# Pairing the placing copies and the slot loads of an attention-and-experts layer, and moving a multiplication to VectorE

## The chip, the cores and the metric

One Trainium2 chip, of which the program uses one core. A core has TensorE (PE; its weight loads are listed apart, as PEld), VectorE (DVE), ScalarE (ACT), GpSimd (POOL) and SyncE (SP), which here only starts transfers. Transfers are carried by 16 DMA engines. The metric is the device time of one execution in microseconds (us); smaller is better.

## What is computed

The reference, cut to what matters. Batch 8, 256 tokens, width 128, 16 heads of 8, 8 experts of which each token uses one:

```python
xn = _layernorm(x)
# attention
q   = heads(xn @ W_q)
lat = layernorm(xn @ W_dkv) * ln_gamma + ln_beta        # 32 wide
k, v = heads(lat @ W_uk), heads(lat @ W_uv)
q, k = apply_rope(q), apply_rope(k)
scores = where(causal, q @ k.T / sqrt(8), -inf)
attention = (softmax(scores) @ v) @ W_o
# experts
logits = xn @ Wr + br
idx, gate = argmax(logits), max(softmax(logits))
expert = (gelu(xn @ W1[idx] + b1[idx]) @ W2[idx] + b2[idx]) * gate
return x + attention + expert
```

## The kernel before

The 2048 tokens are 16 tiles of 128 rows. The program has one instruction list for each engine, with semaphores between them; each list runs in order, so an instruction that waits holds all that stands behind it on its engine. The parts, in order of time:

**Normalisation and routing** (0 to about 38 us). The rows are normalised, every token's expert and its slot are worked out, and GpSimd scatters the rows by 16 indirect transfers (L444) into `xs_dram`, 23 slot tiles of 128 rows sorted by expert.

**Splitting and placing.** Queries (`q` = 0) and keys (`q` = 1) are made in four chunks of 512 tokens. VectorE turns them (`turn`, rotary embedding), and each result in float32 is split into three bfloat16 parts: ScalarE writes the first and the second part (`first_parts` L530, `second_parts` L534), VectorE the remainders (`leave_first` L747, `third_parts` L751). The parts go from `part` into `stk`, where the heads lie as the score matmuls need them; six of the pieces make one stacked operand. This is done by 12 transfers for each chunk and each of the two (L295, 96 in all, 64 KB each, 64 rows of 1 KB), all started by SyncE. ScalarE may not overwrite `part` before the chunk ahead is placed (`placed`, the wait in front of L530). SyncE's list has the chunks in order, with the first four weight loads `load_w1` and the first two slot loads (L313) in between; the placing of chunk 3 stands behind these two slot loads and ahead of the loop over slots.

**The slot loop.** For each of 23 slot tiles: the tile's rows are loaded (`xs<-xs_dram`, L313, 64 KB), turned over on TensorE (`rows_T`, L1033) and copied by ScalarE (L563), multiplied by the expert's first weights (`first_half`, L1041), passed through Gelu by ScalarE (L570), multiplied by the second weights (`second_half`, L1051), and VectorE adds the bias into `y_sb` (`finish_y`, L784). SyncE stores the result (`store_y`, L317) and loads the weights of a later tile (`load_w1`: it reads the expert's number into a register, L320, then loads 322 KB, L321). TensorE's order in iteration t is `rows_T(t + 2)`, `first_half(t + 1)`, `second_half(t)`. From tile 11 on each iteration also has score matmuls of the first attention units between the two halves (`rest_of_queries`, `first_alone`), whose row maxima VectorE reads.

**The attention loop.** 32 units (8 batches of 4 groups of 4 heads). For unit s TensorE makes the scores, ScalarE takes their exponentials (L614), GpSimd sets the masked half to zero (`mask_unit`, L462, two instructions), and TensorE weighs the values in the next iteration (`weigh_values`, L1010). After each batch ScalarE copies the unscaled results and their sums; the sums go to DRAM and back, inverted by VectorE in between (`invert_sums`), and land spread over the partitions (`load_inverses`). GpSimd multiplies by them (`normalise`, L477), in the first unit of every batch from the third on, right after two gathers of expert results (`gather_results`, L454) that it starts in that same unit; then TensorE projects (`project`, L1019, in the third unit), and VectorE adds everything up.

The loop of SyncE's list over the slot tiles, before:

```python
for t in range(SLOT_TILES):
    if t + 2 < SLOT_TILES:
        sp.wait_ge(xsT_done, t + 1)
        load_slots(t + 2)
    store_y(t)                     # waits for the result of tile t
    if t + 4 < SLOT_TILES:
        load_w1(t + 4)
```

## Time and profile before

| | |
|---|---|
| device time, median of 3 runs | 436.33 us (432.06 to 437.87) |
| the profiled execution: its own time | 430.27 us |
| the profiled execution: span, first to last instruction | 428.5 us |
| busy: PE, DVE, ACT, POOL | 233.0, 143.1, 114.9, 98.1 us |
| mean granted clock of TensorE | 0.707 of 2.4 GHz |
| chain that ended last, by engine | PE 35%, SP's queue 20%, DMA 14%, POOL 12%, issue 8%, DVE 5%, ACT 3% |

The profile is of one execution. Its chain of waits goes back from the last instruction, at each step to what released it; the timeline lists instructions in order of time with the idle time ahead of each and its releaser; a table of stretches gives busy times, granted clock and DMA share. "SPq" and "POOLq" are the lists of SyncE and GpSimd when they start transfers. Times in rows are microseconds from the start of the span.

### The profile page before, as it was taken

How to read it: one execution, taken by the hardware profiler on the slowest of the kernel's cores; microseconds unless marked ns; L12 is line 12 of the kernel's file. 1: busy time of each engine (PE TensorE's matmuls, PEld its weight loads, DVE VectorE, ACT ScalarE, POOL GpSimd, SP SyncE). 2: the span in 40 equal slices, each digit the busy share in tenths (PEclk: the TensorE clock that was granted, in tenths of full speed). 3: DMA queues.
4: the chain of work that ended last, by engine and by line, in shares of the span. 5: the costliest groups of instructions: out<-in, count | busy, mean ns of one | idle time of the engine just before them, and what ended most of it. 6: DMA issues, size and time to landing. Idle time of an engine off the chain costs nothing.

```text
span 428.5 us, 5061 instructions
## 1 busy us (share of the span) xinstructions
PE 233.0 (54%) x1744; PEld 153.2 (36%) x1744; DVE 143.1 (33%) x305; ACT 114.9 (27%) x226; POOL 98.1 (23%) x172
## 2 busy tenths in 40 slices
PE   1849533001334533553455555557788679779663
PEld 1824111001334533543334344445444344344432
DVE  5486450520000000000101110112667586776404
ACT  2214111122111211121111111111566454355540
POOL 3027720000000000000000000000366773674663
PEclk9975856555556566565556565656999999889869
DMA  8902664445221112111211111110001110011011
GB/s 245 251 24 64 148 186 103 100 105 86 39 74 55 45 49 80 43 45 53 68 49 45 45 44 43 43 45 18 22 11 30 29 30 29 28 31 34 22 41 38
DMA packets 29488, 27.21 MB, mean 63 GB/s; under 512 B 4820, under 2 KB 24404, under 8 KB 29460
## 3 DMA queue, kind: packets, MB, share of 16 engines
q1 hardware_dynamic: 27384, 24.26, 21.7%
q0 software_dynamic: 1024, 2.10, 1.8%
q10 hardware_dynamic: 1056, 0.52, 0.4%
q8 instruction: 15, 0.25, 0.2%
q14 instruction: 9, 0.07, 0.1%
HBM read 15.11 MB, written 5.23 MB: 47 GB/s over the span
## 4 chain that ended last, share of the span: by engine, by line
PE 35%; SPq 20%; DMA 14%; POOL 12%; issue 8%; DVE 5%; ACT 3%; POOLq 0%
SPq L295 14%; DMA xs<-xs_dram 13%; PE bank L1051 9%; PE wide L1041 9%; POOL probs_all L462 6%; POOL xn L454 4%; ACT probs_all L614 3%; SPq L320 3%; PE bank L918 2%; PE wide L1033 2%; SPq L321 2%; PE bank L1010 2%; PE bank L1019 2%; POOL rot L477 2%; PE bank L860 2%
## 5 line engine op out<-in xcount | busy, mean ns | idle before, releaser
L462 POOL TENSOR_SCALAR_AFFINE_SELECT probs_all<-probs_all 128x512 f32<-128x512 f32 x64 | 39.0, 632 | 288.8 <-ACT probs_all L614 288.6
L1033 PE MATMUL wide<-ident,xs 128*128 128x128 f32 x23 | 10.7, 465 | 130.6 <-DMA xs<-xs_dram 129.3
L784 DVE TENSOR_TENSOR y_sb<-bank,w 128x128 f32<-128x128 f32 x23 | 6.7, 291 | 189.7 <-PE bank L1051 189.7
L614 ACT ACTIVATE probs_all<-wide 128x1536 f32<-128x1536 f32 x32 | 46.4, 1450 | 51.5 <-PE wide L950 51.4
L1033 PEld LDWEIGHTS wide<-ident,xs 128*128 128x128 f32 x23 | 4.1, 180 | 138.1 <-DMA xs<-xs_dram 94.1
L765 DVE TENSOR_REDUCE mx<-bank 128x2 f32<-128x512 f32 x64 | 41.2, 685 | 24.1 <-PE bank L929 23.6
L1051 PE MATMUL bank<-w,xnT 128*128 x184 | 42.3, 405 | 3.1 <-ACT xnT L570 2.5
L1041 PE MATMUL wide<-xsT,w 128*128 128x128 f32 x184 | 43.5, 417 | 0.0
L563 ACT ACTIVATE xsT<-wide 128x128 f32<-128x128 f32 x23 | 6.4, 276 | 136.9 <-PE wide L1033 136.9
L1010 PE MATMUL bank<-probs_all,v_all_pads 128*32 128x128 f32 (+1 forms) x512 | 29.3, 347 | 22.3 <-POOL probs_all L462 22.0
L1041 PEld LDWEIGHTS wide<-xsT,w 128*128 128x128 f32 x184 | 40.8, 325 | 0.2 <-issue 0.2
L1051 PEld LDWEIGHTS bank<-w,xnT 128*128 128x128 f32 x184 | 38.5, 308 | 6.8 <-issue 6.8
L570 ACT ACTIVATE xnT<-wide,w 128x128 f32<-128x128 f32 x92 | 26.2, 368 | 34.5 <-PE wide L1041 34.5
L918 PE MATMUL bank<-causal_neg,ident_b 128*128 128x256 bf16 (+1 forms) x96 | 28.3, 353 | 1.7 <-ACT probs_all L614 0.9
L1010 PEld LDWEIGHTS bank<-probs_all,v_all_pads 128*32 128x32 f32 x512 | 14.4, 112 | 32.2 <-POOL probs_all L462 25.6
L770 DVE TENSOR_REDUCE mx<-bank 128x4 f32<-128x512 f32 x32 | 21.8, 681 | 0.4 <-PE bank L941 0.3
L875 PE MATMUL bank<-latT,w_more 32*128 32x512 f32 x16 | 13.1, 965 | 13.2 <-DVE rot L739 12.5
L941 PE MATMUL bank<-stk 48*128 48x128 bf16 x128 | 19.4, 236 | 0.3
L444 POOL DMA_INDIRECT xs_dram<-xn,slot x16 | 16.2, 1014 | 12.3 <-DVE slot L722 7.7
L950 PE MATMUL wide<-stk 50*128 50x128 bf16 x128 | 18.2, 224 | 0.9 <-ACT probs_all L614 0.7
L530 ACT ACTIVATE part<-rot 128x512 bf16<-128x512 f32 x8 | 5.0, 627 | 46.2 <-DMA stk<-part 40.9
L747 DVE TENSOR_TENSOR rot<-rot,part 128x512 f32<-128x512 f32 x8 | 5.5, 692 | 34.4 <-ACT part L530 34.4
(128 smaller groups left out, 302.1 us busy)
## 6 DMA issues: line engine op xcount, KB each, us to landing
w<-in_W1b SPq DMA_DIRECT2D x23, 322.0 KB, 2.9
stk<-part SPq DMA_DIRECT2D x96, 64.0 KB
xs<-xs_dram SPq DMA_DIRECT2D x23, 64.0 KB, 2.6
ys_dram<-y_sb SPq DMA_DIRECT2D x23, 64.0 KB, 1.5
xs_dram<-probs_all SPq DMA_DIRECT2D x5, 256.0 KB, 7.0
out_rows<-o_sb SPq DMA_DIRECT2D x8, 128.0 KB, 1.9
rot<-inv_dram SPq DMA_DIRECT2D x28, 32.0 KB
x_sb<-in_x ACTq DMA_DIRECT2D x2, 256.0 KB, 4.6
```

Source lines behind the costliest of these rows:

```text
L295: sp.dma_start(stk[r:r + HD, q, :, chunk * CT:(chunk + 1) * CT], src[64 * c:64 * (c + 1), :]).then_inc(placed[q], 16)
L462: pool.affine_select(out=rows, in_=rows, compare_op=ALU.is_ge, fill=0.0, base=0, pattern=[[0, G], [1, P]], channel_multiplier=-1).then_inc ...
L570: ins = nc.scalar.activation(hidT[t % 2][:, c * P:(c + 1) * P], p_pre[t % 2][:, c * P:(c + 1) * P], ACT.Gelu, bias=w1[t % 4][:, F + c:F + ...
L614: nc.scalar.activation(probs[s % 2], p_st[:, :], ACT.Exp, scale=float(HD) ** -0.5).then_inc(exp_done, 1)
L765: v.tensor_reduce(mx[:, pp, 1, c, uu, :], bk.rearrange("p (a n) -> p a n", n=S), AX.X, ALU.max).then_inc(sm_read, 1)
L770: v.tensor_reduce(mx[:, pp, 0, :, uu, :], p_a.rearrange("p (c a n) -> p c a n", c=2, a=2), AX.X, ALU.max).then_inc(sm_read, 1)
L918: mm(bk, ident_b[:, :], causal_neg[:, :].unsqueeze(1).to_broadcast([P, bk.shape[1], P]), start=True, stop=False, skip_group_check=True)
L941: return mm(p_a[:, to:to + P], queries(u, c, a, 0, P, ROWS), keys(u, c, a, 0, ROWS), start=False, stop=(c == 1 and a == 1), skip_group_che ...
L1010: ins = mm(p_o[32 * h:32 * h + 32, q + S - n:q + S], v_pad[g][:, (t * G + h) * VW:(t * G + h + 1) * VW], probs[s % 2][:, lo + k * n:lo + ( ...
L1033: tr(p_xsT[:, 0:P], xs[t % 2][:, :], ident[:, :]).then_inc(xsT_done, 1)
L1041: ins = mm(p_pre[t % 2][:, c * P:(c + 1) * P], w1[t % 4][:, c * P:(c + 1) * P], xsT[t % 2][:, :], start=True, stop=True)
L1051: ins = mm(p_y[:, 0:D], hidT[t % 2][:, c * P:(c + 1) * P], w2[:, bass.ds(e * (FC * D) + c * D, D)], start=(c == 0), stop=(c == FC - 1))
```

## The change

Five edits:

- `part` holds two chunks, so a placing transfer carries two: 48 transfers of 128 KB (64 rows of 2 KB) take the place of 96 of 64 KB. The first half (chunks 0 and 1) is started by SyncE, behind the first four weight loads and ahead of the first slot loads; the second half (chunks 2 and 3) by GpSimd, ahead of its values and masks. Each half has its own semaphore. ScalarE waits for a placed half only at chunk 2. TensorE waits for the second half only where unit 16 needs it.
- Chunk 3 is split inside the slot loop: its turning and its parts stand behind the first four results on VectorE and behind the first Gelus on ScalarE.
- `xs` and `y_sb` hold two slot tiles; one load and one store move two tiles. SyncE's loop is rewritten with that.
- `normalise` goes from GpSimd to VectorE; GpSimd starts one gather in every second unit instead of two in every fourth, and ScalarE scales two units later.
- ScalarE runs a one-column Gelu while it waits early on, which loads that function's table there.

The core of the diff:

```diff
+        def place_part(engine, q, half, n, ready):
+
+            engine.wait_ge(ready[q], 2 * half + 2)
+            for k, which in enumerate((Q_PARTS, K_PARTS)[q]):
+                if which == n + 1:
+                    for c in range(2):
+                        r = 64 * c + k * HD
+                        engine.dma_start(stk[r:r + HD, q, :, half * 2 * CT:(half + 1) * 2 * CT],
+                                         part[q][n][64 * c:64 * (c + 1), :]).then_inc(placed[half][q], 16)
...
+            def load_slots(i):
+
+                k = min(2, SLOT_TILES - 2 * i)
+                sp.dma_start(xs[i % 2][:, 0:k, :], slot_rows(xs_dram, i, k)).then_inc(xs_loaded[i % 2], 16)
+
+            def store_y(i):
+                k = min(2, SLOT_TILES - 2 * i)
+                sp.wait_ge(y_copied, 2 * i + k)
+                sp.dma_start(slot_rows(ys_dram, i, k), y_sb[i % 2][:, 0:k, :]).then_inc(y_stored[i % 2], 16)
...
-            place_item(1, 0)
-            place_item(0, 0)
             sp.wait_ge(s_expert, 1)
             for t in range(4):
                 load_w1(t)
-            for chunk in (1, 2):
-                place_item(1, chunk)
-                place_item(0, chunk)
+            for q in (1, 0):
+                for n, ready in enumerate((first_part, second_part, third_part)):
+                    place_part(sp, q, 0, n, ready)
             sp.wait_ge(s_scat, 16 * TILES)
             load_slots(0)
             load_slots(1)
-            place_item(1, 3)
-            place_item(0, 3)
...
             for t in range(SLOT_TILES):
-                if t + 2 < SLOT_TILES:
+                i, odd = divmod(t, 2)
+                if odd and t + 3 < SLOT_TILES:
                     sp.wait_ge(xsT_done, t + 1)
-                    load_slots(t + 2)
-                store_y(t)
+                    load_slots(i + 2)
+                if odd or t == SLOT_TILES - 1:
+                    store_y(i)
                 if t + 4 < SLOT_TILES:
+                    sp.wait_ge(y_copied, t + 1)
                     load_w1(t + 4)
...
+            for q in (1, 0):
+                for n, ready in enumerate((first_part, second_part, third_part)):
+                    place_part(pool, q, 1, n, ready)
...
-                if s % 4 == 0:
-                    gather_results(s // 4)
-                if s >= 8 and s % 4 == 0:
-                    normalise(s // 4 - 2)
+                if s % 2 == 0:
+                    gather_results(s // 2)
...
             def first_parts(q, chunk):
                 act.wait_ge(rot_sum[q], chunk + 1)
-                if chunk > 0:
-                    act.wait_ge(placed[q], 16 * 12 * chunk)
+                if chunk == 2:
+                    act.wait_ge(placed[0][q], 16 * 2 * PARTS)
...
+                if g == 0 and n >= 2:
+                    normalise(n - 2)
                 if s + AHEAD + 1 < UNITS:
                     read_rest(s + AHEAD + 1)
```

SyncE's list in the slot loop, one tile before (`xs` the slot rows, `ys_dram` the results, `w` the weights of one expert, `expert` the expert's number):

```order
L313 DMA xs<-xs_dram 128x128 [waits xsT_done]
L317 DMA ys_dram<-y_sb 128x128 [waits y_copied]
L320 TENSOR_LOAD expert
L320 ISA x2
L321 ISA
L321 DMA w_0<-in_W1b 128x644
```

and two tiles in the changed kernel:

```order
L314 TENSOR_LOAD expert [waits y_copied]
L314 ISA x2
L315 ISA
L315 DMA w_2<-in_W1b 128x644
L303 DMA xs<-xs_dram 128x2x128 [waits xsT_done]
L308 DMA ys_dram<-y_sb 128x2x128 [waits y_copied]
L314 TENSOR_LOAD expert [waits y_copied]
L314 ISA x2
L315 ISA
L315 DMA w_3<-in_W1b 128x644
```

Before, a slot load stands behind the wait for each result; now one load for two tiles stands behind the weights of the even tile and ahead of the wait for the odd tile's result.

GpSimd's list around the first unit of a batch, from the third batch on, before (`probs_all` the exponentials, `v_all_pads` the values of a unit, `xn` the gathered expert rows, `rot_1` the inverse sums):

```order
L462 AFFINE_SELECT probs_all<-probs_all 128x4x128 [waits exp_done]
L462 AFFINE_SELECT probs_all<-probs_all 128x512
L471 COPY v_all_pads<-v_all 128x8x8 [waits pv_done]
L454 DMA xn<-ys_dram,slot 128x128 x2
L477 TENSOR_TENSOR rot_0<-sums_of,rot_1 128x512 [waits proj_done,inv_landed]
L462 AFFINE_SELECT probs_all<-probs_all 128x4x128 [waits exp_done]
```

and in the changed kernel, with the unit behind it:

```order
L454 AFFINE_SELECT probs_all<-probs_all 128x4x128 [waits exp_done]
L454 AFFINE_SELECT probs_all<-probs_all 128x512
L463 COPY v_all_pads<-v_all 128x8x8 [waits pv_done]
L446 DMA xn<-ys_dram,slot 128x128
L454 AFFINE_SELECT probs_all<-probs_all 128x4x128 [waits exp_done]
L454 AFFINE_SELECT probs_all<-probs_all 128x512
L463 COPY v_all_pads<-v_all 128x8x8 [waits pv_done]
L468 TENSOR_TENSOR xn<-xn,x_sb 128x256 [waits s_scaled]
```

One gather is left between the two masks, and the multiplication is gone from this list.

VectorE's list at the same place in the changed kernel (`mx` row maxima, `nm` their negation):

```order
L770 TENSOR_REDUCE mx<-bank 128x2x2 [waits a_done]
L776 TENSOR_SCALAR nm<-mx 128x2x8 [waits sm_read]
L778 SCALAR_TENSOR_TENSOR nm<-mx,nm 128x2x8 [waits s_neg]
L829 TENSOR_TENSOR rot_0<-sums_of,rot_1 128x512 [waits inv_landed]
L765 TENSOR_REDUCE mx<-bank 128x2 [waits b_done]
```

The multiplication now stands here, between the negation and the next reading of maxima; before, these two stood next to each other.

## Rows read from the trace of the kernel before

**Rows 1.** The page, part 4: shares of the chain that ended last, by line.

```profile
SPq L295 14%; DMA xs<-xs_dram 13%; PE bank L1051 9%; PE wide L1041 9%; POOL probs_all L462 6%; POOL xn L454 4%; ACT probs_all L614 3%; SPq L320 3%; PE bank L918 2%; PE wide L1033 2%; SPq L321 2%; PE bank L1010 2%; PE bank L1019 2%; POOL rot L477 2%; PE bank L860 2%
```

**Rows 2.** Stretches: length, busy PE, PEld, DVE, ACT, POOL, PEclk, DMA share, GB/s.

```profile
117.00:201.00 84.00, 38.79 (x170) 35.96 (x170) 2.66 (x10) 14.18 (x50) 0.00 (x0) 0.60 0.19 55
201.00:304.00 103.00, 56.21 (x260) 41.93 (x260) 14.66 (x35) 17.36 (x58) 0.00 (x0) 0.60 0.15 43
316.90:328.60 11.70, 10.09 (x144) 4.67 (x144) 8.67 (x18) 7.51 (x10) 7.56 (x15) 1.00 0.09 23
```

**Rows 3.** Timeline, placing: start, us, engine, line, what, idle before and its releaser.

```profile
44.73 0.69 DVE L743 TENSOR_TENSOR rot<-rot,rot 128x512 f32<-128x512 f32 x1
...
50.02 0.63 ACT L530 ACTIVATE part<-rot 128x512 bf16<-128x512 f32 x1 [7.25 <-DMA stk<-part]
```

**Rows 4.** Chain in order of time, end of the placing: start, us, what.

```profile
106.77 0.60 SPq L295
...
107.42 5.39 DMA xs<-xs_dram
```

**Rows 5.** DMA view, 96 to 112 us: packets and their bytes.

```profile
DMA packets 1572, 1.37 MB, mean 85 GB/s; under 512 B 176, under 2 KB 1572, under 8 KB 1572
```

**Rows 6.** Timeline of the slot loop, from the second result to the third.

```profile
125.18 0.29 DVE L784 TENSOR_TENSOR y_sb<-bank,w 128x128 f32<-128x128 f32 x1 [8.25 <-PE bank L1051]
125.50 0.32 SPq L317 DMA_DIRECT2D ys_dram<-y_sb  x1
126.57 0.35 SPq L321 DMA_DIRECT2D w<-in_W1b  x1
126.96 0.43 SPq L313 DMA_DIRECT2D xs<-xs_dram  x1
129.62 0.47 PE L1033 MATMUL wide<-ident,xs 128*128 128x128 f32 x1 [4.48 <-DMA xs<-xs_dram]
129.89 1.92 PE L1041 MATMUL wide<-xsT,w 128*128 128x128 f32 x8
130.13 0.28 ACT L563 ACTIVATE xsT<-wide 128x128 f32<-128x128 f32 x1 [5.52 <-PE wide L1033]
131.84 1.14 ACT L570 ACTIVATE xnT<-wide,w 128x128 f32<-128x128 f32 x4 [1.44 <-PE wide L1041]
133.45 0.29 DVE L784 TENSOR_TENSOR y_sb<-bank,w 128x128 f32<-128x128 f32 x1 [7.98 <-PE bank L1051]
```

**Rows 7.** Timeline, VectorE: the first and the last of the 23 results.

```profile
116.64 0.29 DVE L784 TENSOR_TENSOR y_sb<-bank,w 128x128 f32<-128x128 f32 x1 [20.13 <-PE bank L1051]
...
303.65 0.29 DVE L784 TENSOR_TENSOR y_sb<-bank,w 128x128 f32<-128x128 f32 x1 [0.28 <-PE bank L1051]
```

**Rows 8.** Timeline, slot loop with score matmuls: transposition, result; one fast product.

```profile
215.19 0.47 PE L1033 MATMUL wide<-ident,xs 128*128 128x128 f32 x1 [4.58 <-DMA xs<-xs_dram]
...
221.15 0.29 DVE L784 TENSOR_TENSOR y_sb<-bank,w 128x128 f32<-128x128 f32 x1 [9.02 <-PE bank L1051]
...
228.72 1.16 PE L1051 MATMUL bank<-w,xnT 128*128 x8
```

**Rows 9.** Timeline, attention loop: a unit where GpSimd gathers and multiplies.

```profile
348.51 1.45 ACT L614 ACTIVATE probs_all<-wide 128x1536 f32<-128x1536 f32 x1 [1.02 <-PE wide L950]
...
348.58 1.27 POOL L477 TENSOR_TENSOR rot<-sums_of,rot 128x512 f32<-128x512 f32 x1
...
351.06 1.02 PE L1010 MATMUL bank<-probs_all,v_all_pads 128*32 128x256 f32 x16 [2.57 <-POOL probs_all L462]
...
352.01 2.08 PE L1019 MATMUL bank<-w_o,rot 128*128 128x128 f32 x8
...
356.06 1.45 ACT L614 ACTIVATE probs_all<-wide 128x1536 f32<-128x1536 f32 x1 [4.62 <-PE wide L950]
```

**Rows 10.** Groups by line: busy us and mean ns of one, then idle before.

```profile
L454 POOL DMA_INDIRECT xn<-ys_dram,slot x16 | 15.6, 975 | 3.6 <-issue 2.4
...
L743 DVE TENSOR_TENSOR rot<-rot,rot 128x512 f32<-128x512 f32 x8 | 5.5, 692 | 0.3
```

More of the change, by code:

```diff
@@ L198, in layer_program @@
         third_part = [sem(f"third_part{q}") for q in range(2)]
-        placed = [sem(f"placed{q}") for q in range(2)]
+        placed = [[sem(f"placed{h}{q}") for q in range(2)] for h in range(2)]
         v_done = sem("v_done")
@@ L287, in _, with slot_rows @@
             sp.dma_start(w_o[:, :, :], W_o).then_inc(s_wo, 16)
[L289 to L317 removed]
+            def load_slots(i):
[5 more added lines that the diff above has]
+                sp.dma_start(slot_rows(ys_dram, i, k), y_sb[i % 2][:, 0:k, :]).then_inc(y_stored[i % 2], 16)
+            def slot_rows(ap, i, k):
+                return ap[2 * i * P:(2 * i + k) * P, :].rearrange("(k p) d -> p k d", p=P)
             def load_w1(t):
@@ L450, in _, with gather_results @@
                 pool.memset(pad_columns(g, 2 * HD), 1.0).then_inc(s_pad, 1)
-            def gather_results(b):
-                for j in range(b * TPB, (b + 1) * TPB):
-                    pool.indirect_dma_start(out=acc[:, j, :], out_offset=None, in_=ys_dram,
-                                            in_offset=bass.IndirectOffsetOnAxis(slot[:, j:j + 1], 0)).then_inc(s_gath[b % 4], 16)
+            def gather_results(j):
+                pool.indirect_dma_start(out=acc[:, j, :], out_offset=None, in_=ys_dram,
+                                        in_offset=bass.IndirectOffsetOnAxis(slot[:, j:j + 1], 0)).then_inc(s_gath[j // 2 % 4], 16)
             def mask_unit(s):
@@ L547, in _ @@
             nc.scalar.activation(st[:, 8, :], st[:, 7, :], ACT.Sqrt).then_inc(s_latroot, 1)
+            nc.scalar.activation(lexp[:, 1:2], zeros[:, 0:1], ACT.Gelu)
             act.wait_ge(s_latT, 1)
             nc.scalar.activation(latT[:, :], p_latT[:, :], ACT.Copy).then_inc(s_latTc, 1)
-            for chunk in range(CHUNKS):
+            for chunk in range(CHUNKS - 1):
                 first_parts(1, chunk)
@@ L746, in leave_first @@
                 dve.wait_ge(first_part[q], chunk + 1)
-                v.tensor_tensor(rot[q][1][:, :], rot[q][0][:, :], part[q][0][:, :], ALU.subtract).then_inc(rest[q], 1)
+                to = chunk % 2 * CT
+                v.tensor_tensor(rot[q][1][:, :], rot[q][0][:, :], part[q][0][:, to:to + CT], ALU.subtract).then_inc(rest[q], 1)
             def third_parts(q, chunk):
                 dve.wait_ge(second_part[q], chunk + 1)
-                v.tensor_tensor(part[q][2][:, :], rot[q][1][:, :], part[q][1][:, :], ALU.subtract).then_inc(third_part[q], 1)
-            for chunk in range(CHUNKS):
+                if chunk == 2:
+                    dve.wait_ge(placed[0][q], 16 * 2 * PARTS)
+                to = chunk % 2 * CT
+                v.tensor_tensor(part[q][2][:, to:to + CT], rot[q][1][:, :], part[q][1][:, to:to + CT],
+                                ALU.subtract).then_inc(third_part[q], 1)
+            for chunk in range(CHUNKS - 1):
                 turn(1, chunk)
@@ L781, in finish_y @@
                 dve.wait_ge(y_done, t + 1)
-                if t >= 2:
-                    dve.wait_ge(y_stored[t % 2], 16 * (t // 2))
-                v.tensor_tensor(y_sb[t % 2][:, :], p_y[:, 0:D], w1[t % 4][:, F + FC:W1W], ALU.add).then_inc(y_copied, 1)
+                i, odd = divmod(t, 2)
+                if i >= 2 and not odd:
+                    dve.wait_ge(y_stored[i % 2], 16 * (i // 2))
+                v.tensor_tensor(y_sb[i % 2][:, odd, :], p_y[:, 0:D], w1[t % 4][:, F + FC:W1W], ALU.add).then_inc(y_copied, 1)
+            turn(1, CHUNKS - 1)
             for t in range(SLOT_TILES):
                 finish_y(t)
+                if t == 0:
+                    turn(0, CHUNKS - 1)
+                if t in (1, 2):
+                    leave_first(2 - t, CHUNKS - 1)
+                if t == 3:
+                    third_parts(1, CHUNKS - 1)
+                    third_parts(0, CHUNKS - 1)
                 u, half = divmod(t - (SLOT_TILES - 12), 2)
@@ L1101, in _ @@
                     project(attn)
+                if s + AHEAD + 1 == UNITS // 2:
+                    for q in range(2):
+                        pe.wait_ge(placed[1][q], 16 * 2 * PARTS)
                 if s + AHEAD + 1 < UNITS:
```

70 lines of the change are left out of this document (27 added, 43 removed).

## The prediction

> **What bounds the kernel now.** I read four views. First the page's chain of waits by line: the placing copies (L295) and the slot loads (`xs<-xs_dram`) hold 14% and 13% of the span, more than any line of an engine, and GpSimd's masks and gathers come behind them [rows 1]. So the kernel waits for transfers and for the queue that starts them. Then the table of stretches: in the slot loop without score matmuls TensorE is busy 38.79 of 84.00 us at a mean granted clock of 0.60, ScalarE 14.18, VectorE 2.66, DMA share 0.19; nobody is full [rows 2]. Third the timeline of each part, to find the loop that each part goes round in. Last the page's and the trace's groups, for durations.
>
> The slot loop goes round once per tile. A result is copied at 125.18, SyncE stores it (125.50), reads the expert's number, starts the weights (126.57) and only then the next slot load (126.96); TensorE can turn that tile at 129.62, and the next result is copied at 133.45 [rows 6]: 8.27 us, of which 4.15 lie between the end of a result and the turning, and the rest is work at the low clock. A load that is needed for tile t + 2 is started only after the result of tile t - 1.
>
> The placing is bound by SyncE's list: one start each 0.65 us [rows 4], 96 times, and ScalarE waits for it (7.25 us ahead of the first part of chunk 1 [rows 3]). Behind the last of them the slot load lands 5.39 us after its start [rows 4], so a backlog stands in the DMA engines too: over 96 to 112 us they moved 85 GB/s [rows 5].
>
> In the attention loop six of the 32 units take twice the time of the others. In one, GpSimd multiplies from 348.58, the mask stands behind that, TensorE idles 2.57 us for it, then projects at the low clock (2.08 us), and the next exponential starts 7.55 us after the last [rows 9].
>
> **The change, part by part.** The sum is made against the profiled execution: span 428.5, time 430.27, 1.4% under the median of 436.33.
>
> *Start of the slot loop.* The earliest time of chunk 1's first key part: its rotation ends at 44.73 + 0.69 = 45.42 on VectorE, ScalarE then needs 0.63 for the part; it now does not wait the 7.25 us [rows 3]. So SyncE starts placing at about 46.1; the four weight loads ahead of it are done by then. 24 starts follow. Nothing before shows a transfer of 2 KB rows, so it is bounded: if only the start counts, 0.65 us each [rows 4]; if the bytes count, 131 KB at the 85 GB/s of the backlog [rows 5], 1.54 us each. I take 1.3 (131 KB at the 101 GB/s that one 65.5 KB transfer per 0.65 us makes): the weight and slot loads grow with their bytes, and I know no reason why this one should not. With 1.5 us from the last start to its landing (an estimate, below the 2.66 us of a slot load, which comes from DRAM [rows 6]) the placed half stands at 46.1 + 31.2 + 1.5 = 78.8. ScalarE's first part of chunk 2 waits for exactly that, and the slot loop stands behind it on ScalarE: two parts (0.63 each) and the remainder on VectorE (0.69) [rows 3, 10], then turning 0.47, two copies 0.28, first half 1.92, Gelu 1.14, second half as long as the first, result 0.29 [rows 6], 8.2 us, with handoffs 9.0. First result at 87.8 instead of 116.9 [rows 7]: **-29.1** (bounds -45 and -23). The early Gelu table is inside this; it is hidden by ScalarE's wait for the latent transposes and saves a load on this path only. If placing is slower, all of this slips one for one.
>
> *The slot loop.* The order rows show that the new load stands behind the weights of the even tile 2i and is needed by the turning of tile 2i + 4, whose result is that of tile 2i + 2 one product earlier. So the loop still has the length of the old one, but it closes over two tiles. Its length: 4.15 us from result to turning, less the store's 0.32 which is no longer ahead of it, plus what a double load adds. That load is not in the trace; it lies between 0 and the 2.66 us of a whole load; I take 0.3, as 65.5 KB at a rate of 200 GB/s or more would. Then from turning to result 4.12 at the low clock [rows 6], about 2.5 at the high one (a product of 1.16 instead of 1.91 [rows 6, 8], and no wait between). So 6.6 to 8.3 us per pair. At the low clock TensorE's work is 2 x 3.9 (38.79 us for 10 tiles [rows 2]); it would be busy over 90%, where it was busy half; with 10.09 of 11.70 us busy the granted clock was 1.00, with 38.79 of 84.00 it was 0.60 [rows 2]. At the high clock it would idle over 2 us in each pair, and fall at times. I take 7.5. With score matmuls turning to result was 6.25 us at the low clock [rows 8], so 10.4 per pair, with TensorE's own work at 9.4 (56.21 us for 12 tiles [rows 2]); at the high clock about 7.6; I take 9.0. From the first to the last result: 5 pairs of 7.5, 5 of 9.0, and a last pair without loads of 7.0: 89.5. Meanwhile GpSimd places the second half: 24 starts, which as starts of a gather cost 0.98 us each [rows 10] and 0.3 between, about 31 us, in which slot loads share the engines. A load behind a backlog landed in 5.39 us instead of 2.66 [rows 4, 6], so at most 2.7 us more in each of five pairs, at least nothing; I take 5 in all. 94.5 instead of 187.0 [rows 7]: **-92.5** (bounds 77 and 116 us, and 24 more if a double load took the time of two). What chunk 3 adds on VectorE and ScalarE in the first four tiles (seven instructions of 0.69 and four of 0.63 [rows 3, 10]) lies in their idle time: VectorE was busy 2.66 of 84 us, ScalarE 14.18 [rows 2]. Without that cover it would cost up to 7 us once. GpSimd is idle there too; its values and masks are not due before the last result. A store of two tiles is waited for only when its buffer is used again, two pairs later, and the loop keeps more than 13 us for it.
>
> *The attention loop.* The multiplication (1.27) and the second gather leave the place between two masks [rows 9]; the mask is 1.27 + 0.98 + 0.3 = 2.5 us earlier [rows 9, 10], TensorE's wait of 2.57 us goes, and the projection and what follows should run at the high clock. The gap of 7.55 becomes 7.55 - 2.57 - 1.3 = 3.7, where 1.3 is half of the 2.08 and of the little behind it that ran at the low clock. Six such gaps, some smaller: 3 us each, 18; two batches without the multiplication gain 1 each. The second gather now stands where GpSimd waited for an exponential, and costs nothing; the scaling of its rows, two units later on ScalarE, is wanted only a batch later. On VectorE the multiplication costs 0.69, the price of the same shape there [rows 10]; it stands ahead of the reading of maxima, for which TensorE waits, and waits for the inverse sums, whose way over DRAM now has to fit into a shorter batch. I give back 0.5 us in each of six batches: **-17** (bounds -8 and -24).
>
> Sum: 428.5 - 29.1 - 92.5 - 17 = 289.9, time 291.7; on the scale of the median 296. I say 293.
>
> **The rivals.**
>
> *The second half costs what it did.* The bytes placed are the same; at 85 GB/s the first half ends 5.8 us later and each of five slot loads in GpSimd's 31 us loses 2.7 rather than 1. For it: the backlog at 107 us. Against it: from 117 on the DMA share was 0.19. 291.7 + 5.8 + 9 = 306. The Trainium skill (DMA: Bandwidth & Descriptors, Issuing engines are not separate DMA queues) says that transfers started by several engines run on the same 16 DMA engines and save only the time of starting them. By that rule this is the case to expect; no row here has plain transfers from two queues side by side.
>
> *TensorE stays at the low clock.* 5 x 0.8 more, and 5 x 1.4: 303. For it: 0.60 over the whole slot loop [rows 2]; against: TensorE would be over 90% busy.
>
> *Only starts count, and the clock is high.* Placed 15.7 us earlier, pairs of 6.6 and 7.6: 291.7 - 15.7 - 11.5 = 264.
>
> *The load comes one tile late* (the change does not do what it says). If the pair's load had to follow the odd tile's result, 4.1 us would be added to each of ten pairs: 333. The order rows speak against it.
>
> *Slower than before.* GpSimd's starts are slow: the second half is needed by unit 16's scores, in about the eleventh step of the attention loop, near 210 us. To reach 430 us the placing from GpSimd, begun near 90, would have to end at about 350, 10.8 us for each of 24 transfers; a gather's start takes 0.98 [rows 10].
>
> **How the numbers follow.** Forecast 0.55 (275 to 312); second half 0.17; low clock 0.13; starts only 0.10; a tile late 0.03; slow GpSimd 0.02. The range goes from between the forecast and the 264 case to past the 306 and 303 cases with both causes together, 317,: 268 to 322; the late tile, the slow GpSimd and part of the 264 case stay out. 2% is about what a measurement of this kernel can tell from no change. Faster by more than that in all cases but the last: 0.97; the same 0.01; slower 0.02.
>
> **What would show it.** In the changed profile: the first result copied near 88 us; results in pairs some 7.5 us apart, later 9; the slot loads still the waits ahead of each even tile's turning, landing near 3 us; a granted clock well over 0.60 in the slot loop; no 2.5 us idle of TensorE at the masks, batches near 12.5 us; VectorE's multiplication at 0.7 us. It would be wrong most of all by the drain of 128 KB placing transfers, of which the start of the loop has 24, and by the clock.

## The result, and the profile after

The changed kernel takes 328.61 us (median of 4 runs, 324.64 to 330.04), the kernel before 435.04 beside it: a ratio of 0.749, with an interval of 0.739 to 0.760. The forecast was 293 with a range of 268 to 322. Executions of one kernel fall into a faster and a slower group: ratios compare the faster ones (here 324.64 and 327.18), times are medians of all, and the parts read below come from one profiled execution each, which for the changed kernel and for e1, f1, f10 and f11 is the longest of its kernel. The profiled execution took 330.04 us, its span is 328.3, and its page has, with busy times and the chain by line:

```profile
PE 197.3 (60%) x1744; PEld 127.0 (39%) x1744; DVE 133.8 (41%) x312; ACT 113.4 (35%) x227; POOL 105.2 (32%) x189
...
PEclk9999995555555858775789989899997999999997
DMA  7960626555550849998344433200010111111111
...
DMA xs<-xs_dram 17%; DMA stk<-part 9%; SPq L277 6%; PE bank L1070 6%; POOL probs_all L454 5%; PE wide L1060 5%; PE bank L1028 3%; ACT probs_all L608 3%; PE bank L936 3%; PE bank L878 2%; DMA rot<-inv_dram 2%; ACT xnT L559 2%; POOL xn L446 2%; PE bank L947 1%; PE bank L1037 1%
```

Beside [rows 1], SyncE's placing starts fell from 14% to 6%, but what took their place is the placing transfers themselves, 9%, and the slot loads grew from 13% to 17%. A slice is 8.2 us. The DMA row stands at 5 in slices 8 to 12 (the first half alone) and at 8 to 9 in slices 14 and 16 to 19 (the second half beside the slot loop; in slice 15, at 4, GpSimd waits for the next parts). There lie both misses.

The timeline of the placing (start, us, queue or engine, what, idle before and its releaser):

```profile
46.09 23.93 SPq L277 DMA_DIRECT2D stk<-part  x24
70.06 7.05 SPq L303 DMA_DIRECT2D xs<-xs_dram  x2
73.88 0.63 ACT L517 ACTIVATE part<-rot 128x512 bf16<-128x512 f32 x1 [23.38 <-DMA stk<-part]
98.58 0.63 ACT L517 ACTIVATE part<-rot 128x512 bf16<-128x512 f32 x1 [22.69 <-DMA stk<-part]
106.10 0.29 DVE L785 TENSOR_TENSOR y_sb<-bank,w 128x128 f32<-128x128 f32 x1 [2.85 <-PE bank L1070]
```

SyncE begins at 46.09, as forecast. But the 12 key copies are placed only at 73.9 and the 12 of the queries at 98.6: 2.3 and 2.06 us a copy where I took 1.3. The DMA view from 75 to 98 us:

```profile
DMA packets 1041, 1.50 MB, mean 65 GB/s; under 512 B 103, under 2 KB 377, under 8 KB 1041
```

The timeline of three slot loads and the turnings that wait for them, two beside GpSimd's copies and one behind them:

```profile
107.77 0.42 SPq L303 DMA_DIRECT2D xs<-xs_dram  x1
118.54 0.47 PE L1052 MATMUL wide<-ident,xs 128*128 128x128 f32 x1 [10.58 <-DMA xs<-xs_dram]
...
137.97 0.52 SPq L303 DMA_DIRECT2D xs<-xs_dram  x1
154.07 0.47 PE L1052 MATMUL wide<-ident,xs 128*128 128x128 f32 x1 [15.69 <-DMA xs<-xs_dram]
...
165.98 1.51 SPq L303 DMA_DIRECT2D xs<-xs_dram  x1
169.27 0.33 PE L1052 MATMUL wide<-ident,xs 128*128 128x128 f32 x1 [2.88 <-DMA xs<-xs_dram]
```

From start to turning a load takes 10.8 and 16.1 us beside the copies and 3.3 behind them. The table of stretches shows the same split (columns as in [rows 2]):

```profile
107.00:160.00 53.00, 18.20 (x105) 17.64 (x104) 5.33 (x12) 10.13 (x34) 13.96 (x27) 0.68 0.82 112
160.00:220.00 60.00, 44.50 (x318) 36.44 (x317) 15.24 (x37) 22.59 (x77) 0.00 (x0) 0.91 0.37 104
```

In the attention loop, an exponential, VectorE's multiplication, the weighing of values and the projection:

```profile
258.28 1.45 ACT L608 ACTIVATE probs_all<-wide 128x1536 f32<-128x1536 f32 x1 [1.68 <-PE wide L968]
259.55 0.68 DVE L829 TENSOR_TENSOR rot<-sums_of,rot 128x512 f32<-128x512 f32 x1
...
261.36 0.86 PE L1028 MATMUL bank<-probs_all,v_all_pads 128*32 128x256 f32 x16 [0.33 <-POOL probs_all L454]
...
264.69 1.16 PE L1037 MATMUL bank<-w_o,rot 128*128 128x128 f32 x8
```

TensorE's wait for the mask is 0.33 instead of 2.57 us, and the projection takes 1.16 instead of 2.08 [rows 9].

### The profile page after: what moved, and what is told of

The parts are those of the page before. It is cut to its first block, busy times and chain, and to the rows that moved or that the text cites. A ratio compares the mean times of both kernels' runs of the same rounds, so it can differ in the third digit from the quotient of the medians.

```text
span 328.3 us, 4969 instructions
## 1 busy us (share of the span) xinstructions
PE 197.3 (60%) x1744; PEld 127.0 (39%) x1744; DVE 133.8 (41%) x312; ACT 113.4 (35%) x227; POOL 105.2 (32%) x189
## 4 chain that ended last, share of the span: by engine, by line
DMA 30%; PE 29%; SPq 11%; DVE 10%; ACT 8%; POOL 7%; issue 5%; DVEq 0%; POOLq 0%; ACTq 0%
DMA xs<-xs_dram 17%; DMA stk<-part 9%; SPq L277 6%; PE bank L1070 6%; POOL probs_all L454 5%; PE wide L1060 5%; PE bank L1028 3%; ACT probs_all L608 3%; PE bank L936 3%; PE bank L878 2%; DMA rot<-inv_dram 2%; ACT xnT L559 2%; POOL xn L446 2%; PE bank L947 1%; PE bank L1037 1%
## 5 line engine op out<-in xcount | busy, mean ns | idle before, releaser
L454 POOL TENSOR_SCALAR_AFFINE_SELECT probs_all<-probs_all 128x512 f32<-128x512 f32 x64 | 40.9, 663 | 114.9 <-ACT probs_all L608 114.3
L1052 PE MATMUL wide<-ident,xs 128*128 128x128 f32 x23 | 8.5, 371 | 87.3 <-DMA xs<-xs_dram 85.9
L765 DVE TENSOR_REDUCE mx<-bank 128x2 f32<-128x512 f32 x64 | 41.1, 683 | 15.9 <-PE bank L947 15.8
L277 POOL DMA_DIRECT2D stk<-part x24 | 13.5, 569 | 64.5 <-ACT part L517 51.5
L1070 PE MATMUL bank<-w,xnT 128*128 x184 | 30.9, 321 | 3.7 <-ACT xnT L559 3.0
L1028 PE MATMUL bank<-probs_all,v_all_pads 128*32 128x128 f32 (+1 forms) x512 | 28.1, 337 | 6.1 <-POOL probs_all L454 5.7
L1060 PE MATMUL wide<-xsT,w 128*128 128x128 f32 x184 | 31.1, 325 | 0.0
L1070 PEld LDWEIGHTS bank<-w,xnT 128*128 128x128 f32 x184 | 27.8, 231 | 6.0 <-issue 6.0
L1060 PEld LDWEIGHTS wide<-xsT,w 128*128 128x128 f32 x184 | 29.3, 241 | 0.1
L936 PE MATMUL bank<-causal_neg,ident_b 128*128 128x256 bf16 (+1 forms) x96 | 25.1, 316 | 3.7 <-DVE mx L765 2.1
L517 ACT ACTIVATE part<-rot 128x512 bf16<-128x512 f32 x8 | 5.0, 627 | 54.2 <-DMA stk<-part 46.1
L959 PE MATMUL bank<-stk 48*128 48x128 bf16 x128 | 18.3, 224 | 0.3
```

Of the source, the lines that this page charges most:

```text
L277: engine.dma_start(stk[r:r + HD, q, :, half * 2 * CT:(half + 1) * 2 * CT], part[q][n][64 * c:64 * (c + 1), :]).then_inc(placed[half][q], 16)
L454: pool.affine_select(out=rows, in_=rows, compare_op=ALU.is_ge, fill=0.0, base=0, pattern=[[0, G], [1, P]], channel_multiplier=-1).then_inc ...
L765: v.tensor_reduce(mx[:, pp, 1, c, uu, :], bk.rearrange("p (a n) -> p a n", n=S), AX.X, ALU.max).then_inc(sm_read, 1)
L936: mm(bk, ident_b[:, :], causal_neg[:, :].unsqueeze(1).to_broadcast([P, bk.shape[1], P]), start=True, stop=False, skip_group_check=True)
L959: return mm(p_a[:, to:to + P], queries(u, c, a, 0, P, ROWS), keys(u, c, a, 0, ROWS), start=False, stop=(c == 1 and a == 1), skip_group_che ...
L1028: ins = mm(p_o[32 * h:32 * h + 32, q + S - n:q + S], v_pad[g][:, (t * G + h) * VW:(t * G + h + 1) * VW], probs[s % 2][:, lo + k * n:lo + ( ...
```

## The experiments

All runs in one table, from VectorE's first and last result and the span of the profiled execution; medians of 4 to 6 runs where the label has an R, else one run. The parts are of the profiled execution alone, so a row need not add up to its time. "Placed" is when ScalarE could overwrite the query parts; it is blank where each chunk is placed by itself. How far such parts vary: six runs (the changed kernel, e2, f6, f9, f8, e5) have the same slot loop and second half, and their loops take 110.8 to 115.3 us; fourteen have the attention loop of the changed kernel, and their last column goes from 105.6 to 113.5. The diffs below are cut to the lines that matter; the counts that other waits need with them are left out, and comments are added.

| run | time, us | placed | first result | first to last result | last result to end |
|---|---|---|---|---|---|
| forecast | 293 (sum 291.7) | 78.8 | 87.8 | 94.5 | 107.6 |
| before (profile shown ahead) | 430.3 | | 116.6 | 187.0 | 124.9 |
| the changed kernel R | 328.6 | 98.6 | 106.1 | 113.9 | 108.3 |
| e1_rows_1k R | 332.6 | 99.5 | 106.6 | 124.1 | 109.7 |
| e2_paced | 331.3 | 102.2 | 109.3 | 114.6 | 105.6 |
| f6_four_in_flight | 332.6 | 98.9 | 106.1 | 115.3 | 109.5 |
| f1_lane_by_lane R | 331.8 | 99.1 | 107.2 | 115.1 | 113.5 |
| f3_before_block_order | 446.6 | | 132.4 | 188.6 | 123.8 |
| f9_first_half_as_before R | 314.0 | 81.1 | 88.0 | 111.2 | 110.1 |
| f8_two_queues R | 316.3 | 87.2 | 94.3 | 110.8 | 109.4 |
| e3_no_second_half | 303.5 | 98.6 | 105.5 | 86.9 | 109.0 |
| f10_two_queues_both R | 327.8 | 86.9 | 93.8 | 124.2 | 110.5 |
| f11_both_halves_small R | 301.7 | 81.6 | 88.8 | 104.1 | 110.3 |
| f12_second_half_spread R | 303.0 | 80.8 | 87.9 | 100.2 | 112.4 |
| f13_small_and_spread R | 301.8 | 81.3 | 88.2 | 101.3 | 106.4 |
| g1_small_first_no_second | 285.3 | 82.3 | 90.4 | 84.5 | 107.7 |
| f4_tile_loads | 428.3 | 98.7 | 106.5 | 211.0 | 109.0 |
| e5_normalise_on_gpsimd | 348.4 | 99.1 | 106.9 | 115.2 | 124.4 |

### Why a 128 KB copy takes over 2 us

**Smaller copies, same order** (each copy in two).

```diff
-    engine.dma_start(stk[r:r + HD, q, :, half * 2 * CT:(half + 1) * 2 * CT], part[q][n][64 * c:64 * (c + 1), :])
+    for j in range(2):
+        o = half * 2 * CT + j * CT
+        engine.dma_start(stk[r:r + HD, q, :, o:o + CT], part[q][n][64 * c:64 * (c + 1), j * CT:(j + 1) * CT])
```

> As the changed kernel, but each placing transfer of two chunks is sent as two of one chunk (64 KB, rows of 1 KB), on both queues; same bytes, order and waits, 96 starts. Theory R (rows of 2 KB are slow in themselves: 2.1 us for 128 KB against 0.65 to 0.77 for 64 KB before): the first half stands at 46 + 48 x 0.65 to 0.77 + 2 = 79 to 85, first result at 88 to 94 instead of 106.1, and the slot loads beside GpSimd's half land in 4 to 8 us instead of 9 to 16; time 295 to 312. Theory B (the backlog of bytes in the DMA engines makes them slow, whatever the rows): the same 64 GB/s, first result at 104 to 108, time 322 to 330.

Placed at 99.5: smaller rows alone, in this order, where a copy and the next go to the same partitions, bring nothing.

**Less backlog**: SyncE waits until at most one, or at most two, copies of each 64-row block are in flight.

```diff
+    if half == 0 and sent[q][c] > 0:
+        engine.wait_ge(lane[c][q], 16 * sent[q][c])
```

> As the changed kernel, but SyncE starts a placing transfer of the first half only when the one of the same 64 partitions before it has landed: at most two (keys) to four (at the change to queries) are in flight, so no backlog stands. Theory B: each transfer drains in 0.65 to 1.3 us plus part of its latency, two abreast; first half in under 24 x 1.6 = 38 us, first result at or before 95. Theory R: 2.06 us or more for each of 24 as before, first result at 106 or later, up to 120 where the latency is no longer hidden.

> The changed kernel, with SyncE waiting before a placing start until at most two transfers of each 64-row block are in flight (four in all; the run with one of each in flight took 4.45 us a pair, of which an unknown share was the landing of a lone transfer). Order, sizes and queues stay. Theory P: the rate stays near 60 GB/s and the first result near 106: 326 to 333 us. Theory B (backlog): the queries are placed near 80 to 85 us, the first result near 90: 308 to 316 us.

Placed at 102.2 and 98.9: neither brings the half forward. With four copies in flight one still begins every 2.08 us. With two, the placing stands still for about 0.9 us ahead of each pair, which takes back what the pair itself gains. So a queue longer than four copies is not the cause.

**Another order, same size**, and the reverse on the kernel before.

```diff
-    for k, which in enumerate((Q_PARTS, K_PARTS)[q]):
-        if which == n + 1:
-            for c in range(2):
+    for c in range(2):
+        for k, which in enumerate((Q_PARTS, K_PARTS)[q]):
+            if which == n + 1:
```

> The changed kernel, with the loop over the two 64-row blocks c outside the loop over the rows k of a part, so that neighbouring placing transfers go to different rows of stk (k, k+2, ... of one block) where the changed kernel sends two neighbours to row groups 64 partitions apart (the kernel before has this order). Nothing else differs; sizes and starts stay. In the changed kernel 12 copies of the first half take 27.8 us for the keys (46.1 to 73.9) and 24.7 us for the queries, 2.06 to 2.3 us each, about 60 GB/s, while the kernel before moved 100 GB/s in its order. Theory P (the group of partitions that neighbouring transfers write sets the rate): 1.3 us each, queries placed near 80 us instead of 98.6, first result near 88 instead of 106.1, GpSimd's half drains faster as well, in all 18 to 30 us less: 299 to 311 us. Theory B (the rate falls because some ten 128 KB transfers stand in the queue at once): no change, 326 to 331 us.

> The kernel before, with its loops over c and k in the placing exchanged, so that it has the order of the changed kernel; its 96 transfers of 64 KB, starts and chunks stay. Theory P: its placing falls from 100 GB/s (0.65 us a transfer, bound by the starts) to about 60 GB/s, 1.03 to 1.1 us a transfer. Of the 72 transfers of chunks 0 to 2 and 24 of chunk 3, which end at 112.8 us now, 30 to 40 us more are needed for the last; the first result comes at 140 to 155 us instead of 116.9: 460 to 475 us. Theory B, or any theory in which the size of the changed kernel's transfers matters: no change, 432 to 438 us.

The order alone does not help the changed kernel (placed at 99.1), against the expectation. But it costs the kernel before 15.8 us at the first result, less than the 23 to 38 expected:

```profile
59.48 42.74 SPq L295 DMA_DIRECT2D stk<-part  x48
...
132.43 0.29 DVE L784 TENSOR_TENSOR y_sb<-bank,w 128x128 f32<-128x128 f32 x1 [18.83 <-PE bank L1051]
```

48 starts now take 0.89 us each instead of 0.65 [rows 4]; its slot loop stays as it was, 188.6 against 187.0.

**Size and order together as before**: 48 copies of 64 KB, rows k innermost, for the first half only.

```diff
+    order = [(k, c, j, 1) for j in range(2) for c in range(2) for k in range(PARTS)]
```

> The changed kernel, with the first half placed as the kernel before did it, in 48 copies of 64 KB with 1 KB rows, chunk by chunk, lower block before upper, the rows k innermost; GpSimd's half stays at 24 copies of 128 KB. The run with 1 KB rows in the changed kernel's order and the run with 128 KB copies in the old order both stayed at 60 GB/s. Theory Q: small rows and neighbours in other partitions together let two copies overlap, as in the kernel before (108 GB/s in its packet records): the starts bind again, 0.65 us each, queries placed at 79 to 83 us, first result 88 to 92: 308 to 318 us, and the 128 KB copies of the first half bring nothing. Rival (the old rate hung on something else, such as the pauses between the old kernel's chunks): queries placed at 95 to 99 us, 325 to 333 us.

Its timeline:

```profile
46.20 31.80 SPq L281 DMA_DIRECT2D stk<-part  x48
64.94 0.63 ACT L521 ACTIVATE part<-rot 128x512 bf16<-128x512 f32 x1 [14.33 <-DMA stk<-part]
...
81.05 0.63 ACT L521 ACTIVATE part<-rot 128x512 bf16<-128x512 f32 x1 [14.09 <-DMA stk<-part]
...
87.98 0.29 DVE L789 TENSOR_TENSOR y_sb<-bank,w 128x128 f32<-128x128 f32 x1 [2.26 <-PE bank L1074]
```

and its DMA view from 54 to 78 us:

```profile
DMA packets 2716, 2.52 MB, mean 105 GB/s; under 512 B 320, under 2 KB 2696, under 8 KB 2715
```

Twice the starts, and the half is placed 17.5 us earlier. It is also 18 us earlier than in f1, which has nearly the same order and joined copies, and than in e1, which has copies of the same size in the new order. So with the old order, joining two chunks in one copy costs the first half 18 us; with the new order small copies are as slow.

**Two queues**: SyncE starts the lower block's copies, ScalarE the upper block's.

```diff
-    place_part(sp, q, 0, n, ready)
+    place_part(sp, q, 0, n, ready, (0,))      # c = 0
...
+    place_part(act, q, 0, n, ready, (1,))     # c = 1, after ScalarE's parts of chunk 1
```

> The changed kernel, with the first half placed from two queues: SyncE starts the copies of the lower 64-row block (c = 0), ScalarE those of the upper one (c = 1), 12 each; sizes stay, GpSimd's half stays. In the changed kernel's packet records a 2 KB packet takes 308 ns with about 8 in flight (8 x 2048 B in 308 ns are 53 GB/s) while one copy is written alone, and 165 ns (about 100 GB/s) in the short stretches where two neighbouring copies overlap. Theory Q (a copy's 8 destination partitions take 53 GB/s, and two copies to different partitions run side by side only as far as the queue lets them overlap): two queues keep two copies under way, 95 to 105 GB/s, the queries are placed at 78 to 82 us, the first result comes near 88 to 91: 306 to 317 us. Rival S (two queues are served as one, so that the copies still go one after the other; the Trainium skill says for this in SBUF - State Buffer, section on issuing two DMAs to hit both halves, that two concurrent copies at partitions 0 and 64 gained 6%): 322 to 330 us.

Placed at 87.2, between the two expectations: 41.1 us for 24 copies instead of 52.5, a rate 1.28 times as high. The first result comes at 94.3, 11.8 us earlier.

The trace's packet records (each packet's start, duration and size) show it from below, for the copies in a stretch:

```
kernel, us               bytes   median ns   in flight   GB/s
before, 65 to 90          1024          72         7.0    102
f9, 55 to 77              1024          74         7.1    101
f3, 65 to 100             1024         105         8.0     69
e1, 75 to 96              1024         155         8.8     62
after, 75 to 96           2048         307         8.4     63
f1, 75 to 96              2048         307         8.4     62
```

On average some seven to nine packets are in flight in these stretches; what differs is how long one takes. In the changed kernel the first copy runs from 47.52 to 48.96, 1.44 us; from the third on a copy takes 2.1 to 2.7 us, and one begins every 2.08. In e2 it shows again: the copy that follows a pause takes 1.44 to 1.49 us, the one right behind it 1.7 to 2.2. So the price of a 128 KB copy is about 1.45 us by itself, and 2.1 to 2.3 in a train of its like. Copies of 64 KB in the old order do not lose this: 0.65 us each, at the rate of the starts. Smaller rows alone (e1) or the old order alone (f1) do not bring it back, both together do. Why it takes both, no run settles. The Trainium skill (SBUF — State Buffer, Door 1: The DMA port swizzle) has a rate set by the ports that the partitions reach; by its formula the eight adjacent partitions of a copy reach two, of 27.2 GB/s each, an estimate of 54 GB/s. Eight packets of 2048 B in 307 ns are 53 GB/s, but the copy after a pause moved 131 KB in 1.44 us, 91 GB/s, which that limit would not let through, and neighbouring copies, which by that formula reach different ports in the changed kernel and in f1 alike, stayed at 62 to 63 GB/s; so the runs do not bear it out as the cause. For two concurrent transfers, one at partition 0 and one at partition 64, the Trainium skill (SBUF — State Buffer, "Can I just issue two DMAs to hit both halves?") has a gain of 6%; here two queues placed the half at 1.28 times the rate, and the measurement decides.

### What GpSimd's copies cost the slot loop

**Second half left out** (chunks 2 and 3 of the operand are zeros).

```diff
-    place_part(pool, q, 1, n, ready)
+    pool.memset(stk[64 * c:64 * c + ROWS, q, :, 2 * CT:], 0.0)
```

> The placing of chunks 2 and 3 is left out (zeros stand in their place), so GpSimd starts no transfers beside the slot loop; all else as in the changed kernel. Theory: the late slot loads (10.7, 8.9 and 16.1 us to landing) come from these 24 transfers alone: loads of 3.0 to 3.3 us throughout, first result still at 106, from the first to the last result 85 to 92 us instead of 114, time 300 to 308. Rival: the splitting of chunk 3 on VectorE and ScalarE holds the first tiles up: the first four pairs stay 5 us or more longer than later ones and time stays above 316.

The loop falls from 113.9 to 86.9 us: the copies cost it 27.0. The stretch of this run over the same 53 us as above, with TensorE busy twice as long in it:

```profile
107.00:160.00 53.00, 35.41 (x254) 31.76 (x253) 10.35 (x25) 20.86 (x72) 0.00 (x0) 0.90 0.43 123
```

**Second half from two queues, smaller, or spread**: f10 gives ScalarE the upper block of both halves; f11 cuts both halves as f9 does the first; f12 is f9 with one of GpSimd's copies in flight at a time; f13 is f11 with two.

```diff
+    if half == 1:                                          # f12
+        if sent[q] > 0:
+            engine.wait_ge(placed[1][q], 16 * sent[q])
+        sent[q] += 1
```

> As f8_two_queues, and the second half from two queues too: GpSimd starts its 12 lower copies, ScalarE the 12 upper ones (six after slot 4, six after slot 5). Theory Q: the second half too moves 95 to 105 GB/s and is through in 25 to 30 us instead of 53, so that fewer slot loads meet it; ScalarE loses 12 starts of about 0.6 us. Against f8 10 to 15 us less: 293 to 306 us. Rival S: as the changed kernel or slower by ScalarE's starts, 326 to 338 us. Rival C (the slot loads lose the same time to the same bytes however fast they go): as f8, 306 to 318 us.

> f9_first_half_as_before with the second half in the same form too: 48 copies of 64 KB with 1 KB rows from GpSimd's queue, chunk by chunk, lower block before upper, the rows k innermost. GpSimd needs 48 x 0.56 = 27 us for its starts. In f9 the second half's 24 copies run for about 50 us beside the slot loop and cost it about 26 us (328.6 against 303.5 where they were left out). Theory L (the loss goes with the time for which the copies are under way): 100 GB/s halve that time, 10 to 15 us less than f9: 298 to 306 us. Theory C (the loss goes with the backlog of bytes that a slot load finds in the 16 engines, however the copies are cut): no gain against f9, 310 to 320 us.

> f9_first_half_as_before with GpSimd waiting for each of its copies to land before it starts the next (one in flight; 24 copies of 128 KB, about 3.5 us each, so about 85 us instead of 50). Theory C (backlog): a slot load or a weight load meets one copy at most, 2 us of packets instead of a queue of ten, and less than half of the copies meet a load that is on the path: the loss falls from 26 to 8 to 15 us: 297 to 304 us. Theory L: the copies are under way longer, the loss is the same 26 us or more: 312 to 325 us.

> f11_both_halves_small with GpSimd keeping at most two of its 64 KB copies in flight, so that the second half is both quick to write (1 KB rows, neighbours in other partitions) and never a queue that a load must wait behind. f11 gained about 12 us on f9_first_half_as_before, f12_second_half_spread about 11; without the second half the span was 282.6. If each of the two removes its own part of the loss (about 29 us in f9): 288 to 297 us. If both remove the same part, and what is left goes with the bytes alone: 299 to 304 us.

f10 went the wrong way: with copies arriving from two queues one slot load, started at 119.97, is turned only at 139.75, its result waits 22.36 us, and the loop takes 124.2 us where f8 took 110.8:

```profile
143.67 0.29 DVE L792 TENSOR_TENSOR y_sb<-bank,w 128x128 f32<-128x128 f32 x1 [22.36 <-PE bank L1077]
```

f11 and f12 both shorten the loop, from the 111.2 of f9 to 104.1 and 100.2. The times to landing of GpSimd's copies (least, median, most), first f9, then f11, then f12:

```profile
DMA to landing us min/median/max: 4.6/11.5/19.8
```

```profile
DMA to landing us min/median/max: 3.5/7.3/11.3
```

```profile
DMA to landing us min/median/max: 3.9/4.1/6.0
```

The packet records agree. In the changed kernel, from 107 to 150 us, GpSimd's copies run as 4 KB packets of 499 ns, and beside them a 512 B packet of a slot load takes 72 ns in the median and a 2576 B packet of the weights 265; from 160 to 200, without them, 27 and 104. In f12 the medians are 27 and 104 all through. What f11 and f12 share is a copy that lands sooner, so that a load meets a shorter backlog. How long the half is under way does not decide: its packets run from 90.2 to 129.2 us in f9, from 92.2 to 129.5 in f11, and from 91.9 to 194.4 in f12, which loses least. So f11 came out in the range of the theory that wanted this time halved, but not by that way. f13 cuts and spreads and gains nothing on top (loop 101.3, time as f11): both take away the same 7 to 11 us of the loop, and by the medians f11, f12 and f13 all take 11 to 12 us less than f9. Against the 84.5 of g1 (the last run below), 16 to 20 us stay in the forms tried. Not all of that is waiting: TensorE is busy 69.84 us in the loop of f12 and 60.88 in that of g1, with the same products at a mean granted clock of 0.80 and 0.90. Whether the copies bring the lower clock about, no run shows.

**Neither miss**: f9 without the second half, whose part of the operand is zero.

> f9_first_half_as_before without the second half's copies (chunks 2 and 3 of the stacked keys and queries stay zero, written by GpSimd). If the two misses (the price of a 128 KB copy in the first half, and the slot loads that meet GpSimd's copies) are the whole error of the forecast, this run has neither: first result at 88, slot loop of about 90 us, attention of 107 us, 283 to 289 us (the forecast with its 5 us of contention was 292). If a third miss is left: 293 us or more.

285.3 us, where the forecast without its 5 us of contention would have been 287. That the sum fits so well is in part chance: the first result came 2.6 us later than forecast, the loop took 5.0 less than the 89.5, and the rest fits. But no error of the size of the two misses is left.

### The two terms that held

**Loads and stores for one slot at a time again**, with SyncE's list in the order of before.

```diff
-    sp.dma_start(xs[i % 2][:, 0:k, :], slot_rows(xs_dram, i, k))
+    sp.dma_start(xs[t % 2][:, :], xs_dram[t * P:(t + 1) * P, :])
```

> The changed kernel with slot rows loaded and results stored for one slot at a time, as before (64 KB each, two buffers); placing by two chunks and by two queues, and the normalisation on VectorE, stay. Theory of the prediction (a load's 5 us of issue, landing and first use stood in every slot and now stands in every second): the slots after GpSimd's transfers are through take about 8 us each again instead of 4.1, and 8 to 16 us each while they run, so that the slot loop takes 190 to 230 us instead of 113.9: 405 to 445 us. Rival (what the loop gained came from somewhere else, such as the clock or the moved placing): 330 to 360 us.

The loop takes 211.0 us, 24 more than the kernel before, which had no copies beside it, and 97 more than the changed kernel. The granted clock in it is 0.60 again, as before. So the pairing, with the order of the list that goes with it, is the whole gain of the loop, the higher clock included.

**Multiplication and both gathers back on GpSimd.**

```diff
-    dve.wait_ge(inv_landed, (n + 1) * 64)
-    v.tensor_tensor(attn, sums_of[n % 2][:, :], recip, ALU.mult)
+    pool.wait_ge(inv_landed, (n + 1) * 64)
+    pool.tensor_tensor(attn, sums_of[n % 2][:, :], recip, ALU.mult)
```

> As the changed kernel, but the multiplication by the inverse sums and both gathers of a batch stand on GpSimd again in the batch's first unit. Theory: the attention loop goes back to about 124 us from 107, the gap of the third unit to 7 us with TensorE idle 2.5 us for the mask, time 340 to 346 against 325 to 330. Rival: the gain came with the clock or the loads and not with the place of these instructions: under 5 us more.

The end part takes 124.4 us, against 108.3 and the 124.9 of before. The stall of [rows 9] is back:

```profile
269.61 0.99 PE L1029 MATMUL bank<-probs_all,v_all_pads 128*32 128x256 f32 x16 [2.56 <-POOL probs_all L454]
...
270.53 2.08 PE L1038 MATMUL bank<-w_o,rot 128*128 128x128 f32 x8
...
274.60 1.45 ACT L618 ACTIVATE probs_all<-wide 128x1536 f32<-128x1536 f32 x1 [6.08 <-PE wide L969]
```

## Why the prediction was wrong, and where it was right

The sign of each part was right, and the slot loads and the placing were the waits, as forecast. But two terms were mis-sized, the first because the rule behind it did not hold, and the time fell outside the range. Forecast and measured: start of the slot loop -29.1 and -10.5, slot loop -92.5 and -73.1, attention -17 and -16.6; together -138.6 and -100.2.

- **First failed step: "I take 1.3" for a 128 KB copy, with bounds 0.65 and 1.54.** It took 2.06 to 2.3 us. The choice scaled the old transfers' rate by their bytes, on the ground that other loads grow with theirs. That ground was weak: the page of before has 322 KB of weights landing in 2.9 us and 64 KB of slot rows in 2.6. A copy that follows a pause did take 1.44 us, inside the bounds; one behind its like does not. And 85 GB/s was no floor, since it belonged to the small copies with a backlog. With the old copies (f9) the half is placed at 81.1 against 78.8, and the first result comes at 88.0 against 87.8: the start at 46.1 held, the placing was 2.3 us later, and the way from there took 6.9 us instead of 9.0.
- **Second failed step: "I take 5 in all", at most 2.7 us for each of five loads.** It was 27.0 in all (e3). The price came from one load behind a backlog on its own queue [rows 4]. Here all loads met 24 copies from another queue: three slot loads took 9 to 16 us from start to turning, and the copies were through not in 31 us but in 46 (107 to 153). The form of the copies that the first step mis-priced made this one larger too; f11 shows 7 us of it.
- **The slot loop without contention: 89.5**; measured 86.9 (e3) and 84.5 (g1). The parts of chunk 3 were covered, as forecast: in g1 the first four pairs of results come 6.9, 6.6, 6.7 and 6.6 us apart. What the early Gelu brings, no run shows by itself. Once GpSimd's copies are through, the pair loads start 6.5, 7.9, 8.2 and 9.3 us apart (159.44, 165.98, 173.87, 182.04, 191.29), near the 7.5 and 9.0 taken. The clock term held as well: 0.91 in that stretch, against 0.68 beside the copies, where TensorE waits.
- **Attention: -17**, measured -16.6, with the multiplication at 0.68 us on VectorE. That the two agree to 0.4 us is luck: the same attention loop took 105.6 to 113.5 us in other runs. The mechanism is shown by e5.
- **The rivals.** "The second half costs what it did" came nearest in cause, but its 306 priced both causes far too low: 5.8 for the slower first half, which cost 18, and 9 more for the loads, not 22 more. The rule of the Trainium skill beside it (DMA: Bandwidth & Descriptors, Issuing engines are not separate DMA queues) pointed the right way: copies from GpSimd's queue slowed SyncE's loads. In f8, though, a second queue raised the rate 1.28 times, where by that rule it saves only the time of starting; the measurement decides. "The load comes one tile late" came nearest in number, 333, by chance: once the copies are through, a load starts ahead of the odd tile's result (159.44 against 160.90). The low clock fell too (0.91 behind the copies), and the slow starts of GpSimd (562 ns in the median).

## What to carry to other kernels

Joining transfers halves the starts, but a rate read from one form of transfer need not carry over to another by its bytes: here size and order of the old copies set it together, and a floor taken from them is no floor. Try the joined form in a train, as the kernel will run it. And price a background transfer by what the loads on the path lose to it while it is under way, not by its starts: here 3.1 MB from an idle queue cost 27 us, and cutting and spreading it gave back 7 to 11.

The version to keep is f11_both_halves_small: two slots per load, the multiplication on VectorE, but 64 KB copies in the old order for both halves. It takes 301.72 us, a ratio of 0.699 (0.694 to 0.704) to the kernel before, where the changed kernel has 0.749 (0.739 to 0.760). f13_small_and_spread is no different from it: 0.699 (0.695 to 0.702).

## What was not expected of the hardware

The copies keep seven to nine packets in flight on average, at 62 and at 101 GB/s alike, so that the DMA share tells little of their rate: 0.55 at 65 GB/s (the changed kernel, 75 to 98 us) and 0.47 at 105 (f9, 54 to 78). The same copy takes 1.44 us after a pause and 2.33 in a train. And more starts can be faster: 48 copies needed 31.8 us of starting and 34.9 until placed, 24 copies of twice the size 23.9 and 52.5.
